# Recommender forward pass on eight cores: five weight slots in place of seven

### Which function is being tuned?

```python
B, EMB, N_NUM, N_CAT = 1024, 64, 13, 26          # D = (2 + 13 + 26) * 64 = 2624, MLP_DIM = 1024
u, it = user_emb[user_input], item_emb[item_input]
num_vec = (numeric_feats[:, :, None] * num_W[None] + num_b[None]).reshape(B, -1)
cat_vec = tables[j][categorical_feats[:, j]] for the 26 tables, side by side
x0 = jnp.concatenate([u, it, num_vec, cat_vec], axis=-1)
x = x0
for i in range(4):                               # Wc: 4 x 2624 x 2624
    x = x0 * (x @ Wc[i] + bc[i]) + x
h = jax.nn.relu(x0 @ W0 + b0)                    # W0: 2624 x 1024
for i in range(3):                               # Wh: 3 x 1024 x 1024
    h = jax.nn.relu(h @ Wh[i] + bh[i])
return jax.nn.sigmoid(jnp.concatenate([x, h], axis=-1) @ Wf + bf)
```

### Which lines change?

`raw` and `w_lo` have five slots in place of seven. The transfer of tile i waits until tile i - 5 has been multiplied. The four slots of `w_hi`, the tiles, their order and all arithmetic stay.

```diff
-RAW, HEADS = 7, 4
+RAW, HEADS = 5, 4
```

### What did one profiled run look like?

How to read it: one execution, slowest core, us unless ns; L and a number is a source line. 1 busy time by engine, 2 the same in 40 slices (tenths; PEclk the granted TensorE clock), 3 DMA queues, 4 the chain that set the end, 5 groups by cost and what they waited for, 6 DMA issues and landing times.

```text
span 418.4 us, 4549 instructions; the slowest of 8 cores (413.1 to 418.4 us)
## 1 busy us (share of the span) xinstructions
PE 383.2 (92%) x1806; PEld 320.8 (77%) x1806; DVE 330.6 (79%) x241; ACT 273.7 (65%) x227; POOL 50.5 (12%) x37
## 2 busy tenths in 40 slices
PE   0887689999999999999998999999999998899997
PEld 0565377978878998998886998988986766688776
DVE  1568767778687986878988797788869888899795
ACT  3566457565565875768866675866858776766673
POOL 3888820000000000001110000200000000000000
PEclk9989679999999999999999999999999999999999
DMA  7999999999999999999999999999999999999980
GB/s 228 326 322 310 263 344 344 338 345 340 338 348 345 344 333 334 344 342 336 336 341 348 346 334 339 336 338 348 320 320 345 339 352 332 339 339 348 322 289 16
DMA packets 17855, 135.46 MB, mean 324 GB/s; under 512 B 2357, under 2 KB 2758, under 8 KB 5158
## 3 DMA queue, kind: packets, MB, share of 16 engines
q1 hardware_dynamic: 16910, 134.19, 94.9%
q0 software_dynamic: 896, 0.92, 1.4%
q10 hardware_dynamic: 28, 0.05, 0.0%
HBM read 135.03 MB, written 0.13 MB: 323 GB/s over the span
## 4 chain that ended last, share of the span: by engine, by line
PE 45%; DMA 38%; DVE 9%; ACT 6%; issue 1%; SPq 0%; ACTq 0%; DVEq 0%
PE ps L642 43%; DMA raw<-stream 38%; DVE w_lo L563 7%; ACT w_hi L449 6%; PE ps L593 1%; DVE x L491 1%; PE ps L600 1%; DVE xT_hi L480 1%; ACT wfh L396 0%; PE ps L764 0%; ACT f_blocks L380 0%; PE ps L697 0%; PE ps L614 0%; ACT x0T_hi L402 0%; DVE x L508 0%
## 5 line engine op out<-in xcount | busy, mean ns | idle before, releaser
L563 DVE TENSOR_TENSOR w_lo<-raw,w_hi 128x2624 fp32r<-128x2624 f32 (+9 forms) x150 | 291.0, 1973 | 75.8 <-ACT w_hi L449 75.6
L449 ACT CAST w_hi<-raw 128x2624 fp32r<-128x2624 f32 (+9 forms) x150 | 242.3, 1645 | 102.1 <-DMA raw<-stream 98.4
L642 PE MATMUL ps<-w_hi,xT_hi 128*128 128x438 f32 (+3 forms) x252 | 59.3, 369 | 1.7 <-ACT w_hi L449 1.7
L642 PE MATMUL ps<-w_lo,xT_hi 128*128 128x438 f32 (+3 forms) x252 | 58.3, 364 | 1.0 <-DVE w_lo L563 0.9
L642 PE MATMUL ps<-w_hi,x0T_hi 128*128 128x512 f32 (+4 forms) x194 | 57.7, 375 | 1.0 <-ACT w_hi L449 0.9
L642 PE MATMUL ps<-w_hi,xT_lo 128*128 128x438 f32 (+3 forms) x252 | 57.4, 361 | 0.0
L642 PE MATMUL ps<-w_hi,x0T_lo 128*128 128x512 f32 (+4 forms) x194 | 56.3, 367 | 0.0
L642 PE MATMUL ps<-w_lo,x0T_hi 128*128 128x512 f32 (+4 forms) x194 | 51.2, 376 | 2.9 <-DVE w_lo L563 2.8
L642 PEld LDWEIGHTS ps<-w_lo,xT_hi 128*128 128x128 f32 (+1 forms) x252 | 45.8, 188 | 5.8 <-DVE w_lo L563 3.2
L642 PEld LDWEIGHTS ps<-w_hi,xT_hi 128*128 128x128 f32 (+1 forms) x252 | 45.0, 189 | 6.5 <-issue 4.0
L642 PEld LDWEIGHTS ps<-w_hi,xT_lo 128*128 128x128 f32 (+1 forms) x252 | 46.4, 188 | 2.7
(11 more groups left out here) (73 smaller groups left out, 182.6 us busy)
## 6 DMA issues: line engine op xcount, KB each, us to landing
raw<-stream SPq DMA_DIRECT2D x60, 1312.0 KB, 17.9
raw<-stream SPq DMA_DIRECT2D x29, 1024.0 KB, 16.4
raw<-stream SPq DMA_DIRECT2D x6, 1313.0 KB, 18.7
raw<-stream SPq DMA_DIRECT2D x4, 1280.0 KB
raw<-stream SPq DMA_DIRECT2D x4, 512.0 KB, 15.2
raw<-stream SPq DMA_DIRECT2D x3, 656.0 KB
raw<-stream SPq DMA_DIRECT2D x2, 867.0 KB, 12.8
raw<-stream SPq DMA_DIRECT2D x2, 704.0 KB
```

Of the source, the lines that this page charges most:

```text
L449: nc.scalar.copy(slot(w_hi, i, a, b), slot(raw, i, a, b)).then_inc(s_hi, 1)
L563: nc.vector.tensor_tensor(slot(w_lo, i, a, b), slot(raw, i, a, b), slot(w_hi, i, a, b), ALU.subtract).then_inc(s_lo, 1)
L642: return nc.tensor.matmul(ps[:, ph.bank0 + c, 0:n], st[where, pos, :], moving[where, a:a + n], start=start, stop=stop, skip_group_check=ph ...
```

### How fast was the old version?

| | |
|---|---|
| Time, median of 3 (lowest to highest) | 419.85 us (419.11 to 420.2) |
| Profiled execution: its time, its span | 420.19 us, 418.4 us |
| PE busy | 383.2 us, 92% |
| DVE busy | 330.6 us, 79% |
| ACT busy | 273.7 us, 65% |
| Queue of the weights (q1) | 134.19 MB, 94.9% of 16 engines' span |
| Chain that ended last, by engine | PE 45%; DMA 38%; DVE 9%; ACT 6% |

### What did the forecast say?

The prediction took the weight transfers to set the pace where the change acts; 1.5 us (long tiles) + 3.5 us (short tiles) = 5 us over 419.85 gave 425 us, range 419.8 to 435.

### Did it help?

Slower: a run takes 1.7% more time than it did.

| | before | after |
|---|---|---|
| Time, median (lowest to highest) | 419.48 us (418.72 to 420.2) | 426.76 us (423.68 to 428.52) |
| Profiled execution: its time, its span | 420.19 us, 418.4 us | 428.52 us, 426.7 us |
| PE busy | 383.2 us | 387.7 us |
| Queue of the weights (q1), share of 16 engines' span | 94.9% | 92.9% |
| Chain by engine | PE 45%; DMA 38%; DVE 9% | PE 54%; DMA 25%; DVE 12% |

The ratio is 1.0167, 95% interval 1.0139 to 1.0195: slower by 7.0 us (5.8 to 8.2). In the experiments only ratios are compared, because some executions were disturbed and pull the plain medians up.

What follows compares the result with a forecast made beforehand.

Steps and rivals of the forecast that it cites:

- the stream is the limit, so an empty queue is paid: Queue near full from 60 to 360 us at 336 to 342 GB/s; every microsecond it is empty there is paid.
- five slots change nothing while the tiles are processed as they land: Long tiles: turn 19.8 us, a usual hold of 7.2 us leaves 12.5 us to land the next; queue stays full.
- long tiles lose 1 to 2 us at the openings of the cross stages: Cross-stage openings, where TensorE lags: about 1 us lost at some openings, 1 to 2 us in all.
- the hold at an opening: Long tile's slot where TensorE lags behind cross-stage openings: estimated held 10 us, leaving 9.7 us to land the next.
- short tiles turn too fast for five slots and cost 3 to 4 us from 308 to 365 us: About 308 to 365 us: five tiles turn in 15.4 us, growing by about 1 us in 15; 3 to 4 us.
- the hold of 8 to 12 us: Tile landing at 330.97 us: held 8 to 12 us, leaving 4 to 7 us against an estimated 7 us landing.
- the last stage hides its late issues: Last stage: TensorE alone fills the chain from 365 us; its slack should hide most late issues; no size given.
- The rival, that two transfers under way are enough: Wherever landings end the wait, chain slots held 7 us, not 10: time stays 419.9 us; within 0.3% had chance 0.20.
- the sum of 5 us: Whole kernel: 1.5 us for long tiles plus 3.5 us for short ones, over 419.85 us, about 425 us.

### Why the prediction had the time right and its sum wrong

The main cause of the 7.0 us: with five slots the transfer queue runs empty, or nearly so, at the three places where TensorE falls behind the stream of weights. L1 and L2 are the second and third cross layer, N3 is the part of the last one that works on the numeric features. The DMA share fell below 1 at the opening of L1 (2.2 us of transfer time lost in the mean of the cores), at the opening of L2 (3.0 us) and from the end of L2 into N3 (2.0 us), 7.2 us together, and elsewhere between 60 and 400 us by no more than 0.1 us beyond the kernel before. As the stream sets the pace of the whole kernel, what it loses comes back as time.

**That the stream is the limit, so an empty queue is paid: right.** Over seven kernels (five slots, and the six experiments) the time follows the lost transfer time to within 1.6 us, from 0.8 us lost and 0.4 us slower to 10.5 us lost and 11.5 us slower.

**That five slots change nothing while the tiles are processed as they land: right.** From 60 to 120 us the rate was 342 GB/s with seven slots and with five.

**That long tiles lose 1 to 2 us at the openings of the cross stages: the term was mis-sized.** With seven slots in memory, but the transfers of L1 and L2 (tiles 28 to 72, long ones) waiting for the tile five places back as with five slots, the kernel took 4.3 us more (2.4 to 6.2). The step that failed is the hold at an opening, the time from a tile's landing to the release of its slot. The prediction had 10 us for it, for one tile, and from it a single loss of about 1 us at some openings.

For the first tile 10 us is about right at the full clock: 9.8 to 10.5 us on three cores of that run. But the nine tiles behind it were held for 10.2 to 12.3 us. TensorE, which sits idle for 1.6 us at the opening until VectorE is done, then takes 3.6 to 4.0 us for each tile of 1312 KB, and the stream brings one in 3.95 us, so it hardly catches up. The queue stays thin for 40 us: on a core that kept the full clock, the DMA share was 0.93, 0.93, 0.95 and 0.94 in the four stretches of 10 us from 120 us on, 2.5 us in all.

Where the granted clock is at its lower level as TensorE goes on, six matmuls take 2.56 us in place of 1.43, and the hold is longer still. On core 4 of the kernel with five slots the first tile was held for 14.7 us. Of the 19.8 us in which five slots of 3.95 us turn, that leaves 5.1 us to land the next, and a transfer of 1312 KB, issued just as the one before it landed, took 7.4 us there. That core lost 4.8 us from 120 to 160 us; one core of the same kernel that kept its full clock lost 0.7 us.

On this clock the Trainium skill, page "TensorE: Matmul & The Clock Gate", section "What's actually happening", says that the gate follows the engine's recent activity and knows two levels, and that where it switches differs from run to run. The traces agree: between 120 and 140 us a lower clock shows on four of eight cores in the trace of the kernel before, and on two and one in the traces of two runs that up to there issue, wait and compute just as it does. With five slots it shows on seven.

**That short tiles turn too fast for five slots and cost 3 to 4 us from 308 to 365 us: wrong from 330 us on.** With the distance of five at all tiles of the first two stages and of L3, 48 of 112, the short ones of L3 among them, the kernel took 0.4 us more (-0.5 to 1.2), and the kernel with five slots lost 0.4 us of transfer time from 330 to 400 us, the kernel before 0.3. The step that failed is the hold of 8 to 12 us that was given to a tile of 1024 KB. It was misread: in the kernel before, the very tile that landed at 330.97 us was cast, subtracted and multiplied as follows.

```profile
331.05 1.91 ACT L449 CAST w_hi<-raw 128x2048 fp32r<-128x2048 f32 x1 [0.87 <-DMA raw<-stream]
...
332.99 2.29 DVE L563 TENSOR_TENSOR w_lo<-raw,w_hi 128x2048 fp32r<-128x2048 f32 x1 [0.98 <-ACT w_hi L449]
...
335.33 1.20 PE L642 MATMUL ps<-w_lo,f_blocks 128*128 128x512 f32 x4 [1.07 <-DVE w_lo L563]
```

Its last product ends at 336.53 us, and at 336.56 us SyncE issues the transfer that waited for the slot: a hold of 5.6 us. The subtractions and products up to 342.75 us, which stand behind it on the chain of waits, belong to later tiles. A later tile of 1024 KB, in the kernel with five slots:

```profile
391.43 2.00 ACT L449 CAST w_hi<-raw 128x1024 fp32r<-128x1024 f32 x2 [0.68 <-DMA raw<-stream]
...
392.74 2.35 DVE L563 TENSOR_TENSOR w_lo<-raw,w_hi 128x1024 fp32r<-128x1024 f32 x2
...
395.79 1.09 PE L642 MATMUL ps<-w_lo,x0T_hi 128*128 128x512 f32 x4
```

It is held from 391.43 to 396.88 us, 5.5 us. With a turn of 15.4 us (five tiles of about 3.1 us) such holds leave 9.8 us, and the median landing of a tile of 1024 KB was 9.7 us.

**The third place.** The predicted window of short tiles, 308 to 365 us, holds a real loss, 2.0 us up to 330 us. What starts it is TensorE behind the stream, after VectorE and ScalarE have put the scaling and splitting of the feature blocks between two casts. A lag there costs on long tiles too: with the distance of five at tiles 73 to 91 alone 2.6 us of transfer time were lost at 270 to 300 us, mostly long tiles, and 2.6 us at 300 to 330 us, shorter ones (4.6 us of time). But the shorter tiles seem to make the same lag dearer, as the prediction reasoned. On core 4 of the kernel with five slots, tiles of 1312 KB that landed at 280 and 285 us were held for 9.5 and 9.0 us and the DMA share stayed at 1.00; tiles of 688 to 1024 KB that landed from 313 to 322 us were held for 7.5 to 9.9 us and it was 0.90 and 0.94 in the two stretches of 10 us from 310 us on. No run separated the length of the tiles from the lag.

**That the last stage hides its late issues: right.** It was among the stages with the distance of five in the run that took 0.4 us more.

**The rival, that two transfers under way are enough: half right.** It holds for 60 to 120 us, 160 to 220 us and 330 to 400 us, and fails where TensorE lags. Too small for the long tiles (1.5 us, where the two openings lost 5.2 us of transfer time) and too large for the short ones (3.5 us, where 2.0 us were lost), the sum of 5 us came out near the 7.0 us measured. That was luck in part, and says nothing for the split.

**Shown and not shown.** That the extra slots absorb TensorE's delays is shown by the pair with a known delay: 3.5 us more work for TensorE at the opening of L1 cost about 1 us with seven slots and about 4.5 us with five. How much of the 7.0 us would be left if the clock never fell was not run, but more than half of the loss at the openings does not hang on it. With the distance of five at L1 and L2 alone, seven cores kept the full clock at the opening of L1 and lost 1.1 to 2.5 us there, and the two that kept it at the opening of L2 lost 1.5 and 2.0 us, the other six 2.3 to 4.1. It is not known whether five slots make the lower clock more frequent: it was seen on more cores with them, but it moves from run to run.

### What carries over to other kernels?

Size a ring of buffers by the longest hold, not by the usual one: turn of the ring (slots times the transfer time of a tile) less the longest time from a landing to the release of the slot must leave a landing, and with room to spare: with 9.8 to 12.3 us of the 19.8 us held on three cores, the DMA share was already down to 0.97 over 40 us. Count a lag for as long as it lasts. Where the consumer is hardly faster than the stream, that is many tiles and not one. Look for the longest hold where stages meet and on every core, since one trace of one core can miss it; and read a tile's hold on that tile itself, from its landing to its last product or to the issue that waited for it, and not on the chain of waits, which passes on to other tiles. A DMA share of 1.00 that has become 0.9 in a few slices of the page shows the place and the price at once.

### What did the runs show of the hardware beyond what was expected?

- The rate of the queue from 60 to 120 us did not depend on whether two transfers more or fewer were under way: 342 GB/s with seven slots and with five (median landings of the whole runs: 16.9 and 10.4 us).
- The granted clock fell at stage openings in kernels whose TensorE is busy for 91 to 92% of the span; the same groups of six matmuls took 2.56 us and 1.43 us within 7 us of time.
- The shortest landing of the kernel with five slots, 226 KB, took 4.8 us, and the two of 867 KB 6.2 us in the median. The Trainium skill, page "DMA: Bandwidth & Descriptors", section "Anatomy of one DMA — SWDGE (gpsimd) path", gives a fixed part of about 2.0 us for a transfer of another kind of queue, beside the part that grows with its size; no run here shows that part by itself. Nearest to a lone transfer is the one of 1312 KB that was issued at 135.24 us, just as the one before it landed: it took 7.4 us, where such a tile takes 3.95 us of a full queue.
